# Window attention before a recurrence: preparation, weight loads, folding and softmax denominators rearranged

## The edit

Preparation: TensorE turns the first two tiles of x, and ScalarE places them, inside the preparation block; the identity is loaded ahead of the other constants; the attention's weights come in fewer DMAs, on two queues; the clearing of the value buffer is split between VectorE and GpSimd. The first two tiles' exchange is a shuffle on VectorE instead of a DMA. The later weights are loaded in ten parts, one behind each of the first tiles' exchanges, by loops that are unrolled on SyncE. The denominators: ScalarE squares the whole bank, takes Ln with a bias of 2^-100 and Exp with scale -0.5, a DMA moves rows 16 to 127 to rows 0 to 111, and VectorE multiplies in the next tile. The folding is done in the slots of the first norm, two jobs to a slot, in banks 6 and 7, with VectorE instead of ScalarE copying; the norm's squares run three slots ahead instead of two (in both norms).

```diff
 def prepare(m, B):
         @block.sync
-            for t in range(2):
-                load_x(m, B, sp, t, t)
-            sp.wait_ge(zeroed, 2)
...
+            load_x(m, B, sp, 0, 0)
+            for s in range(HALF):
+                for n in range(2):
+                    sp.dma_start(m.wt[64 * s:64 * s + 64, W_Q + n, :].rearrange("r (p c) -> r p c", p=HALF),
+                                 qkv_w[FEAT * n:FEAT * n + FEAT, :].unsqueeze(1).broadcast_to([FEAT, HALF, FEAT])).then_inc(qk_in, 16)
+            load_x(m, B, sp, 1, 1)
         @block.scalar
-            act.dma_start(m.const[:, :], a["consts"]).then_inc(const_in, 16)
+            act.dma_start(m.const[:, C_IDENT:C_IDENT + 128], a["consts"][:, C_IDENT:C_IDENT + 128]).then_inc(ident_in, 16)
...
+            place_x(m, B, act, 0, 0, m.bank[X1])
+            act.dma_start(m.const[:, 128:C_END], a["consts"][:, 128:C_END]).then_inc(const_in, 16)
+            place_x(m, B, act, 1, 1, m.bank[AV_ODD])
         @block.tensor
+            pe.wait_ge(ident_in, 16)
+            turn_x(m, B, pe, 0, 0, m.bank[X1])
...
 def window_attention(m, B):
+            def exchange(t, n):                                  # VectorE, tiles 0 and 1
+                dve.wait_ge(S.copied, t * 2 + n + 1)
+                dve.stream_shuffle(rot[:, 2 * n + 1, :], rot[:, 2 * n, :], [f ^ 1 for f in range(32)])\
+                    .then_inc(S.exchanged, 1)
-            def spread(t, half):
-                bank = m.bank[AV_ODD if half else AV_EVEN]
...
-                dve.stream_shuffle(den, bank, [16 + f % 16 for f in range(32)]).then_inc(S.spread, 1)
             def normalise(t, half):
-                at_least(dve, S.inv, t * 2 + half + 1)
+                dve.wait_ge(S.spread[half], t * 16 + 16)
                 at_least(dve, S.proj, t)
-                dve.tensor_tensor(o_t[:, half, :], bank, den, ALU.mult).then_inc(S.normed, 1)
+                dve.tensor_tensor(o_t[:, half, :], bank, den[:, half], ALU.mult).then_inc(S.normed, 1)
             def tile(t, par, kind):
                     if prev and gq == 0:
-                        spread(t - 1, 1)
+                        normalise(t - 1, 0)
                     if prev and gq == 2:
                         normalise(t - 1, 1)
-                    if now and gq == 2:
-                        spread(t, 0)
-                    if now and gq == 3:
-                        normalise(t, 0)
             def invert(t, half):
-                at_least(act, S.spread, H + 1)
-                act.activation(den, den, ACT.Ln).then_inc(S.log, 1)
+                at_least(act, S.av, t * GROUPS_T + 2 * half + 2)
+                at_least(act, S.normed, H - 1)
+                act.activation(inv[:, half], m.bank[AV_ODD if half else AV_EVEN], ACT.Square).then_inc(S.squared, 1)
+                at_least(act, S.squared, H + 1)
+                act.activation(inv[:, half], inv[:, half], ACT.Ln, bias=m.tiny[:, :]).then_inc(S.log, 1)
                 at_least(act, S.log, H + 1)
-                act.activation(den, den, ACT.Exp, scale=-1.0).then_inc(S.inv, 1)
+                act.activation(inv[:, half], inv[:, half], ACT.Exp, scale=-0.5).then_inc(S.inv, 1)
         @block.sync
-            load_rest(m, sp)
...
+            def spread(t, half):
+                sp.wait_ge(S.inv, t * 2 + half + 1)
+                sp.dma_start(den[0:112, half, :], inv[16:128, half, :]).then_inc(S.spread[half], 16)
+            for t in range(TILES + 1):
+                if t > 0:
+                    spread(t - 1, 1)
+                if t + 4 < TILES:
+                    next_x(t + 4, t % 2)
+                if t + 2 < TILES:
+                    exchange(t + 2)
+                if t < TILES:
+                    spread(t, 0)
+                if t + 2 < TILES:
+                    load_rest(m, sp, t)
 def norm_states(m, kind):
+    folding = None if add else Folding(m)
             def slot(s, q):                                      # TensorE
                 if within(s, TILES):
                     variance(s, q)
...
-                if within(s + 2, TILES):
-                    centre(s + 2, (q + 2) % 4)
+                if within(s + 3, TILES):
+                    centre(s + 3, (q + 3) % 4)
+                if not add:
+                    folding.multiply(pe, s)
...
+                if not add:                                      # VectorE
+                    folding.keep(dve, s)
```

More of the change, by code:

```diff
@@ L133, in program @@
         m.eps = sb("eps", [128, 1])
+        m.tiny = sb("tiny", [128, 1])
         m.h = sb("h", [128, COLS, BROWS])
@@ L149, in program @@
         buffers = attention_buffers(m)
+        attention_signals(m)
         prepare(m, buffers)
         window_attention(m, buffers)
-        fold_weights(m)
         norm_states(m, "in")
@@ L165, in prepare, with blank @@
 def prepare(m, B):
-    a, sem, ALU = m.a, m.sem, m.ALU
+    a, sem, ALU, ACT, S = m.a, m.sem, m.ALU, m.ACT, m.S
     m.rows = m.ring[0:64, 0, 0:128]
     ident = m.const[:, C_IDENT:C_IDENT + 128]
-    zeroed, const_in, attn_in, vec_in = (sem(n) for n in ("zeroed", "const_in", "attn_in", "vec_in"))
+    zeroed, ident_in, const_in = (sem(n) for n in ("zeroed", "ident_in", "const_in"))
+    qk_in, v_in, proj_in, vec_in = (sem(n) for n in ("qk_in", "v_in", "proj_in", "vec_in"))
     turned, taken, small, small_out = (sem(n) for n in ("turned", "taken", "small", "small_out"))
-    m.x_ready = [sem(f"at_x_ready{n}") for n in range(2)]
+    qkv_w, qkv_b = a["L0_tok_qkv_w"], a["L0_tok_qkv_b"]
+    def blank(eng, k):
+        rows = slice(64 * k, 64 * k + 64)
+        for n in (1 - k, 3 - k):
+            eng.memset(B.v_den[rows, :, :, :, n * HD:n * HD + HD], 0.0)
+        eng.memset(B.v_den[rows, :, :, :, (2 + k) * HD:(3 + k) * HD], 1.0)
     with m.nc.Block() as block:
@@ L183, in _ @@
+            load_x(m, B, sp, 1, 1)
+        @block.scalar
+        def _(act):
+            act.dma_start(m.const[:, C_IDENT:C_IDENT + 128], a["consts"][:, C_IDENT:C_IDENT + 128]).then_inc(ident_in, 16)
+            act.wait_ge(zeroed, 1)
             for p in range(HALF):
                 half = slice(64 * p, 64 * p + 64)
-                for s in range(HALF):
-                    sp.dma_start(m.wt[64 * s:64 * s + 64, W_Q:W_K + 1, half],
-                                 qkv_w[0:2 * FEAT, :].rearrange("(n r) c -> r n c", n=2)).then_inc(attn_in, 16)
@@ L188, in _ @@
[L188 to L198, removed]
-                .then_inc(vec_in, 16)
-        @block.scalar
-        def _(act):
-            act.dma_start(m.const[:, :], a["consts"]).then_inc(const_in, 16)
+                act.dma_start(m.wt[half, W_V, half], qkv_w[2 * FEAT:3 * FEAT, :]).then_inc(v_in, 16)
@@ new lines, in _ @@
+            act.dma_start(m.wt[0:FEAT, W_PROJ, :].rearrange("r (c x) -> r c x", x=32)[:, :, 0:2 * HD],
+                          a["L0_tok_proj_w"].rearrange("r (c x) -> r c x", x=2 * HD)).then_inc(proj_in, 16)
+            act.wait_ge(zeroed, 2)
+            act.dma_start(m.rows[V_BQ:V_BK + 1, :].rearrange("n (p c) -> n p c", p=HALF),
+                          qkv_b[0:2 * FEAT].rearrange("(n c) -> n c", n=2).unsqueeze(1).broadcast_to([2, HALF, FEAT]))\
+                .then_inc(vec_in, 16)
@@ new lines, in _ @@
+            act.dma_start(m.rows[V_PROJ:V_PROJ + 1, :].rearrange("n (p c) -> n p c", p=HALF),
+                          row_of(a["L0_tok_proj_b"]).unsqueeze(1).broadcast_to([1, HALF, FEAT])).then_inc(vec_in, 16)
+            act.dma_start(m.rows[V_BV:V_BV + 1, :].rearrange("r (c x) -> r c x", x=32)[:, :, 0:2 * HD],
+                          row_of(qkv_b[2 * FEAT:3 * FEAT]).rearrange("r (c x) -> r c x", x=2 * HD)).then_inc(vec_in, 16)
+            act.preload_act_table_set("natural_log_exp_and_others")
@@ L207, in _ @@
             pool.memset(m.eps[:, :], EPS)
+            pool.memset(m.tiny[:, :], 2.0 ** -100)
             pool.memset(m.ones[:, :], 1.0)
+            blank(pool, 0)
+            pool.wait_ge(const_in, 16)
+            for n, c in enumerate((C_MEAN64, C_MEAN128)):
+                pool.tensor_copy(m.mean_r[:, n, :], m.const[:, c:c + 128])
         @block.tensor
         def _(pe):
[L212 to L215, removed]
-            last.then_inc(turned, 1)
-            pe.wait_ge(vec_in, 16 * (2 * HALF + 1))
+            pe.wait_ge(ident_in, 16)
+            turn_x(m, B, pe, 0, 0, m.bank[X1])
+            pe.wait_ge(qk_in, 16 * 4)
+            for n in (W_Q, W_K):
+                last = pe.transpose(m.bank[0][:, 128 * n:128 * n + 128], m.wt[:, n, :], ident)
+            last.then_inc(turned, 1)
+            pe.wait_ge(v_in, 16 * HALF)
+            pe.wait_ge(proj_in, 16)
+            for n in (W_V, W_PROJ):
+                last = pe.transpose(m.bank[1][:, 128 * n:128 * n + 128], m.wt[:, n, :], ident)
+            last.then_inc(turned, 1)
+            turn_x(m, B, pe, 1, 1, m.bank[AV_ODD])
+            pe.wait_ge(vec_in, 16 * 3)
```

(225 more changed lines are left out.)

37 lines of the change are left out of this document (6 added, 31 removed).

## The program it belongs to

```python
qkv = xw @ qkv_w.T + qkv_b                       # xw: 8x8 windows of 64 features, 8 heads of 8
q, k, v = ...                                    # split into heads
q, k = rope2(q), rope2(k)
attn = softmax(q * scale @ swapaxes(k, -2, -1))
h = windows_back(attn @ v) @ proj_w.T + proj_b
h = h + attn_ref(layernorm(h), ...)              # two recurrent layers, tanh over 64 columns
h = h + ffn_ref(layernorm(h), ...)               # 16 experts, routed by segment
```

## Baseline

| what | value |
|---|---|
| time, median of 3 runs | 837.08 us |
| profiled execution's own time | 835.18 us |
| its span in the profile | 833.4 us |
| TensorE busy, share of the span | 742.3 us, 89% |
| ScalarE | 525.8 us, 63% |
| VectorE | 440.6 us, 53% |
| GpSimd | 240.6 us, 29% |
| exchange DMAs, 64 of 128 KB, median from issue to landing | 2.1 us |
| busy in 140 to 170 us: TensorE, VectorE, ScalarE, GpSimd | 29.59, 28.23, 22.43, 26.34 us of 30 |
| busy in 290 to 310 us (first norm): TensorE, VectorE, ScalarE | 15.88, 16.47, 16.91 us of 20 |

### One profiled run, no edit

One profiled execution on the slowest core, in us unless ns is written; L12 is line 12 of the kernel. 1 busy time (PEld: TensorE's weight loads), 2 busy tenths in 40 slices (PEclk: granted clock), 3 DMA queues, 4 the chain that ended last, 5 costly groups with the idle time before them and its releaser, 6 DMA issues. The chain is left out here.

```text
span 833.4 us, 20884 instructions
## 1 busy us (share of the span) xinstructions
PE 742.3 (89%) x7537; PEld 486.7 (58%) x7537; DVE 440.6 (53%) x666; ACT 525.8 (63%) x975; POOL 240.6 (29%) x263
## 2 busy tenths in 40 slices
PE   2496999999987778999899979999899889799997
PEld 1364666666655438888734469888455422266664
DVE  3275999999995583000059930000288844245555
ACT  1264777777764486666569977666488856544442
POOL 0749788898960000000000000000000046522220
PEclk9697999999999798999989989999899999799999
DMA  2261211212000000000000000000000000001111
GB/s 57 86 187 40 67 50 63 69 50 70 25 28 1 1 0 0 1 0 0 0 1 1 0 1 0 1 0 0 1 1 1 0 0 1 1 26 39 39 50 52
DMA packets 31254, 21.03 MB, mean 25 GB/s; under 512 B 20348, under 2 KB 25962, under 8 KB 31210
## 3 DMA queue, kind: packets, MB, share of 16 engines
q1 hardware_dynamic: 31066, 19.98, 7.9%
q10 hardware_dynamic: 144, 0.46, 0.2%
HBM read 7.84 MB, written 4.19 MB: 14 GB/s over the span
## 5 line engine op out<-in xcount | busy, mean ns | idle before, releaser
L1000 PE MATMUL bank<-big,wt 128*128 (+1 forms) x704 | 139.3, 281 | 5.8 <-DVE ring L972 5.8
L905 POOL CAST halves<-big 128x512 fp32r<-128x512 f32 x16 | 9.7, 609 | 443.3 <-ACT big L893 443.2
L1033 ACT ACTIVATE big<-bank,dvec 128x128 f32 x256 | 94.0, 367 | 50.9 <-PE bank L994 42.1
L1000 PEld LDWEIGHTS bank<-big,wt 128*128 128x128 f32 x704 | 109.9, 197 | 6.6 <-DVE ring L972 6.6
L994 PE MATMUL bank<-big,wt 128*128 (+1 forms) x504 | 109.0, 298 | 0.6 <-issue 0.2
L977 DVE TENSOR_TENSOR ring<-big,entry 128x128 f32<-128x128 f32 x4 | 1.2, 292 | 191.2 <-ACT big L1033 190.9
L619 DVE TENSOR_REDUCE big<-bank 128x16 f32<-128x1024 f32 x64 | 78.0, 1219 | 35.0 <-PE bank L511 34.6
L691 ACT ACTIVATE big<-bank 128x1024 f32<-128x1024 f32 x64 | 65.5, 1024 | 44.6 <-PE bank L524 44.6
L511 PE MATMUL bank<-big 32*64 32x256 f32 x1024 | 73.0, 401 | 20.5 <-POOL big L741 17.4
L994 PEld LDWEIGHTS bank<-big,wt 128*128 128x128 f32 x504 | 75.6, 189 | 20.6 <-issue 15.0
L812 PE MATMUL bank<-halves,mean_r 128*128 128x512 f32 x192 | 72.1, 482 | 16.8 <-DVE halves L907 7.0
(11 more groups left out here) (138 smaller groups left out, 1304.0 us busy)
## 6 DMA issues: line engine op xcount, KB each, us to landing
big<-big SPq DMA_DIRECT2D x64, 128.0 KB, 2.1
big<-in_x SPq DMA_DIRECT2D x32, 128.0 KB, 2.3
out<-big SPq DMA_DIRECT2D x32, 128.0 KB, 1.7
const<-in_consts ACTq DMA_DIRECT2D x1, 450.0 KB, 4.3
wt<-in_L_tok_qkv_w SPq DMA_DIRECT2D x16, 2.0 KB
wt<-in_L_tok_qkv_w SPq DMA_DIRECT2D x4, 32.0 KB
wt<-in_L_attn_A_W SPq DMA_DIRECT2D x1, 128.0 KB
wt<-in_L_attn_B_W SPq DMA_DIRECT2D x1, 128.0 KB
```

Of the source, the lines that this page charges most:

```text
L1000: pe.matmul(bank[g][par], w_b[g], x, start=True, stop=False)
L1033: act.activation(state_at(k, g), bank[g][par], ACT.Tanh, bias=bias).then_inc(ready[g], 1)
```

## Expected

Bounds in turn: a chain of transfers and copies at the start, packed TensorE in the steady tiles, the folding behind attention. Savings 9 + 7 + 7 - 1 = 22 us, from 837 to 815 us, range 803 to 828.

## On the chip

Faster: a run takes 2.4% less time than it did.

The changed kernel takes 817.46 us (median of 4, 816.91 to 817.86) against 837.29 us before on the same chip: a ratio of 0.9763, 95% interval 0.9746 to 0.978, so 2.4% or about 20 us faster. The profiled execution's span is 815.2 us instead of 833.4 us.

What follows compares the result with a forecast made beforehand.

Steps and rivals of the forecast that it cites:

- The direction: Whole kernel: faster by over 0.2% at a chance of 0.91, within 0.2% at 0.02, slower at 0.07.
- the preparation and the shuffle: Start: fewer, earlier loads and tiles turned inside the preparation save 6 to 7 us, the shuffle about 2; 9 taken.
- the loads' place: Third tile's rotation: its exchange no longer stands behind all weight loads; saves about 7 us, part of it TensorE's clock.
- I take 0: Steady tiles: no net change, with TensorE nearly never idle and the denominators' added work about covered by the next tile.
- the next tile would cover the denominators' move: Steady tiles: normalising in the next tile about covers ScalarE's two Squares (about 0.6 us each) and a DMA over 2 us.
- VectorE's two shuffles per tile give nothing back: Steady tiles: VectorE loses two shuffles of 743 ns per tile, but TensorE has next to no idle time to give back.
- The bare DMA behind the last tile: Drain: the denominators' DMA has nothing to cover it and adds 1 us.
- The folding: Between attention and first norm: 12 us of serial work go into the norm; 7 us saved.
- the 5 us left for copies and delays: First norm: some 5 us of VectorE copies and delays stay, as VectorE is already about as full as ScalarE.
- the terms of 9, 7, 7 and -1 us: Whole kernel: savings of 9 (start), 7 (third tile's exchange) and 7 (folding), less 1 (drain), summing to 22 us.
- The strongest way to the other side: Steady tiles: denominators 2 us late, TensorE waiting twice per tile; 16 tiles lose up to 64 us, half hidden; 847 us.

## Afterwards

### Why the prediction came out right, and which of its terms did not

The forecast was 815 us, 803 to 828; measured were 817.46 us. The direction and the main sources held, but the 20 us saved are a larger gain less a loss that the forecast took for nothing.

**The main cause: the third tile's exchange no longer stands behind the weight loads, and the preparation is shorter.** The first tile's projection comes at 54.28 instead of 72.74 us, 18.5 us earlier. The forecast took 9 us for the preparation and the shuffle (measured up to the first scores: 9.4) and 7 us for the loads' place (measured from there to the projection: 9.1). The split by stretches is right, but the two do not act apart. With the denominators shuffled as before the change, putting the loads back ahead of that exchange made the kernel 19 us slower (825.43 against 806.58 us): GpSimd waited 19.93 us for the exchange, TensorE 17.08 us for GpSimd, and the projection came at 73.20 us, as before the change, in spite of the shorter preparation. There SyncE issued the 30 loads from 37.43 to 52.79 us, one after the other, and only then the exchange. The kernel before began them at 35.62 us and came to the exchange at 55.62 us. With the loads issued at about the same time, an earlier start only lengthens a wait whose end SyncE sets. Whether the loads had to be cut in parts stays open: in the changed kernel SyncE waits 20.1 us ahead of the fifth tile's x, and issuing all loads in that gap was not tried.

**The step that failed: "I take 0" for the steady tiles.** The forecast saw rightly that TensorE had no idle time to give back, and held that the next tile would cover the denominators' move. It did not. The page's median is 2.9 us from issue to landing for 224 KB; together with Square, Ln and Exp ahead of it the second half's denominators come 5.0 us after the Square's start, and VectorE, which stands in order at the multiplication, waits 1.16 us and hands TensorE 0.44 us of it. The tile went from 12.97 us to between 13.44 and 13.51 us; 14 tiles lost 7.6 us. With the move alone left out the tile took 12.95 us, so it is the move and not the Squares. The reckoning that VectorE's two shuffles per tile give nothing back did hold: with the shuffles in place of the move the tile took 12.97 us. The page "DMA: Bandwidth & Descriptors" of the Trainium skill (section "Anatomy of one DMA — SWDGE (gpsimd) path") gives a fixed cost of about 2.0 us plus the bytes over 436e3 for a DMA issued from GpSimd, where these are issued from SyncE; by it 224 KB are an estimate of 2.5 us. The trace has 2.9 us, and it decides.

**The drain was mis-sized too.** The bare DMA behind the last tile was taken for 1 us; the drain lost 5.0. VectorE waits there for two moves in turn with nothing beside them (4.76 and 3.09 us), and the last projection then runs at half of TensorE's speed, 1.98 instead of 1.08 us. With the move alone left out the drain still lost 1.6 us, so 3.4 of the 5.0 are the move. With the whole of the denominators' part put back as before the kernel took 806.58 us: that part costs about 11 us.

**The folding** was forecast at 7 us saved (12 us of block, less 5 us that stay in the norm) and gave 9.2 with the first norm. With the folding back in its own block, but the first norm otherwise as changed, the kernel took 821.48 us, 4 us more. The trace of that run divides the 9.2: about 5.4 us from the folding's place (10.8 us of block saved against 5.5 us of longer norm), about 2.7 from the norm's deeper stagger and its unrolled loops together, the rest from a block 1.1 us shorter than before. So the 5 us left for copies and delays were right, the folding's place alone gave less than 7 us, and what the forecast did not name made up for it.

**A term was missing:** the second norm has the deeper stagger as well and takes 48.4 instead of 51.7 us. With the second norm alone as before, the kernel took 820.15 us and that norm 53.3 us, its first slots at the lower clock as in the changed kernel. The forecast did not look at it.

So the terms of 9, 7, 7 and -1 us measured 9.4, 9.1, 9.2 and -5.0, beside -7.6 for the tiles and +3.4 for the second norm. The errors cancelled: that the time lay within 2.5 us of the forecast was luck, the sign and the start were not. The strongest way to the other side, denominators landing late for VectorE, did happen, with 0.5 us per tile instead of the 2 us that it reckoned with.

### What to carry to other kernels

Look for the transfer that the next stage waits for, and what its engine has to issue ahead of it: 30 loads ahead of one exchange cost 19 us here, most of it time to issue, and an earlier start gains nothing while these issues set the end of the wait. Taking work off an engine that waits for a full one in its loop gave nothing (12.95 us per tile without VectorE's shuffle, 12.97 us with it), and a DMA in its place put its latency into the chain; place the consumer behind that latency, or keep the work. A stage of a few engines in turn that waits a little in each slot can be worth one more tile of stagger.

### What was not expected of the hardware

The weights' traffic beside the tiles cost nothing that shows: with 512 KB parts loading under them and the shuffle back, the tiles took 12.97 us, as in the kernel before, which had its weights loaded by then. Yet the same loads, issued in a row ahead of a 128 KB exchange, held it up until GpSimd had waited 19.93 us for it, where such an exchange lands after 2.0 us in the median. Small loads are not free to issue: SyncE took 11.7 us for the 26 smaller ones, among them rows of 0.2 to 1 KB at 0.23 to 0.45 us each, and 3.7 us for the four of 512 KB. After the wait of 17.08 us TensorE's products ran at the lower of its two clock levels (granted clock 0.50 from 69 to 72 us; sixteen scores' products in 1.98 us instead of 1.09 us), so the wait cost more than its length.
